# Cross-attention by batch: score groups in pairs, two masked copies around both maxima, last value rows by DMA

### Which function is being tuned?

```python
def _L0_xattn_ref(queries, keys, values, mask):      # x + this(layernorm(x), ctx, ctx, fside)
    q, k, v = queries.reshape(B, L, H, -1), keys.reshape(B, S, H, -1), values.reshape(B, S, H, -1)
    scores = jnp.einsum('blhe,bshe->bhls', q, k)
    A = jax.nn.softmax(scale * scores, axis=-1)
    A = A * mask                                      # (32, 257), after the softmax
    out = jnp.einsum('bhls,bshd->blhd', A, v)
    return jnp.transpose(out, (0, 2, 1, 3)).reshape(B, L, -1)
```

### Which lines change?

TensorE's list now goes by batch (a period): the scores of an odd step and of the even step after it, the values of two batches back, what is due of keys, queries and outputs, and then two turns. VectorE takes the older odd copy, both maxima, and the older even copy. ScalarE takes two exponentials and then the keys. The last value rows come by DMA into one partition of each group of 32, in a V_last set to zero before, and VectorE spreads and masks them in quarters in the first four periods. The constants for the later parts are made in the third period. The mask and the last rows are loaded from ScalarE's queue.

```diff
-                sp.dma_start(last_rows[:, :], ctx[:, S - 1, :]).then_inc(last_in, 16)
-                sp.dma_start(last_tiles[:, :, :], ctx.rearrange("(t j) s c -> j t s c", j=TB)[:, :, S - 1, :]).then_inc(last_in, 16)
-                sp.dma_start(fm[0:L, :], fmask).then_inc(setup_in, 16)
                 load_x(sp, 0, 1)
-                for q in range(1, HQ):
-                    sp.dma_start(fm[L * q:L * q + L, :], fmask).then_inc(mask_in, 16)
-                for k in range(1, TB // 2):
+                load_ctx(sp, 0, 1)
+                sp.wait_ge(vlast_zero, 1)
+                for q in range(HQ):
+                    sp.dma_start(V_last[L * q:L * q + 1, :, :].rearrange("p b (g c) -> p b g c", g=NQ),
+                                 ctx[:, S - 1, :].rearrange("b (g q c) -> q b g c", g=NQ, q=HQ)[q:q + 1]).then_inc(vlast_in, 16)
...
+                def turn_keys(t, j, ahead):
+                    for a, n in enumerate(ahead):
+                        tt, jj = moved(t, j + n, TB)
+                        pe.wait_ge(ctx_in[jj // 2], 16 * (tt + 1))
+                        for k in range(KT):
+                            i = pe.transpose(MISC[:, (KT * a + k) * P:(KT * a + k + 1) * P], V[:, jj, k, :], ident[:, :])
+                        i.then_inc(kt_ps, 1)
...
+                def period(t, i, fresh, final):
+                    h, p = i // HB, i % HB
+                    m = 2 * t + h
+                    scores(t, 2 * i + 1, first=fresh and i == 0)
+                    if not (final and i == NP1 - 1):
+                        scores(*moved(t, 2 * i + 2, STEPS))
+                    if not (fresh and i < 2):
+                        tt, j = moved(t, i - 2, TB)
+                        weigh_values(tt, j, first=fresh and i == 2)
+                    if p == 0:
+                        pe.wait_ge(kt_sb, HB * m + 2)
+                        if not (final and h == 1):
+                            turn_queries(*((t, 1) if h == 0 else (t + 1, 0)))
+                        turn_keys(t, i, (2,))
+                    if p == 1:
+                        pe.wait_ge(kt_sb, HB * m + 3)
+                        if not (final and h == 1):
+                            pe.wait_ge(qt_sb, m + 2)
+                            turn_keys(t, i, (2, 3))
+                        else:
+                            turn_keys(t, i, (2,))
+                    if p == 2 and not (fresh and h == 0):
+                        turn_out(*((t, 0) if h == 1 else (t - 1, 1)), final=final and h == 1)
+                    if p == 3 and not (final and h == 1):
+                        pe.wait_ge(kt_sb, HB * m + 5)
+                        if fresh and h == 0:
+                            pe.wait_ge(dve_set2, 11)
+                        else:
+                            pe.wait_ge(o_r, m)
+                        turn_keys(t, i, (2,))
+                    if not (fresh and i == 0):
+                        tt, n = moved(t, 2 * i - 1, STEPS)
+                        turn_probs(tt, n, first=fresh and i == 1)
+                    turn_probs(t, 2 * i, first=fresh and i == 0)
+                    if fresh and i == 2:
+                        constants()
+                        output_bias()
...
+                pe.wait_ge(qt_sb, 1)
+                pe.wait_ge(kt_sb, 1)
+                turn_keys(0, 1, (0,))
+                scores(0, 0, first=True)
...
+                def period(t, i, fresh, final):
+                    h, p = i // HB, i % HB
+                    more = not (final and h == 1)
+                    exponentials(t, 2 * i + 1, first=fresh)
+                    if p == 1 and not (fresh and h == 0):
+                        keep_sums(*((t, 0) if h == 1 else (t - 1, 1)))
+                    if not (final and i == NP1 - 1):
+                        exponentials(*moved(t, 2 * i + 2, STEPS), first=fresh and i < NP1 - 1)
+                    if p == 0:
+                        keep_keys(t, i, (2,))
+                        if more:
+                            keep_queries(*((t, 1) if h == 0 else (t + 1, 0)), first=fresh and h == 0)
+                    if p == 1:
+                        keep_keys(t, i, (2, 3) if more else (2,))
+                    if p == 3 and more:
+                        keep_keys(t, i, (2,))
...
+                act.dma_start(fm[0:L, :], fmask).then_inc(setup_in, 16)
+                act.dma_start(last_rows[:, :], ctx[:, S - 1, :]).then_inc(last_in, 16)
+                for q in range(1, HQ):
+                    act.dma_start(fm[L * q:L * q + L, :], fmask).then_inc(mask_in, 16)
...
+                def spread_last(c):
+                    dve.wait_ge(vlast_in, 16 * HQ)
+                    v = V_last[:, VC * c:VC * c + VC, :].rearrange("p b c -> p (b c)")
+                    dve.stream_shuffle(v, v, [0] * 32).then_inc(vlast_set, 1)
+                def mask_of_last(c):
+                    v = V_last[:, VC * c:VC * c + VC, :].rearrange("p b c -> p (b c)")
+                    dve.wait_ge(vlast_set, 2 * c + 1)
+                    dve.tensor_scalar(v, v, mask_last, None, ALU.mult).then_inc(vlast_set, 1)
+                def constants():
+                    dve.wait_ge(pe_set2, 1)
+                    dve.tensor_copy(decay[:, :, :], MISC[:, 0:L].unsqueeze(1).to_broadcast([P, HB * NQ, L])).then_inc(dve_set2, 1)
+                    dve.tensor_copy(bcol[:, :], MISC[:, 64:67]).then_inc(dve_set2, 1)
+                    dve.tensor_copy(b1c[:, :], MISC[:, 96:96 + NE * FH]).then_inc(dve_set3, 1)
+                    dve.wait_ge(pool_set3, 2)
+                    dve.tensor_copy(iota_f[:, :], iota_i[:, :]).then_inc(dve_set3, 1)
+                    dve.wait_ge(pe_set2, 2)
+                    dve.tensor_copy(out_bias[:, :], MISC[:, 128:128 + D]).then_inc(dve_set2, 1)
...
+                def period(t, i, fresh, final):
+                    h, p = i // HB, i % HB
+                    if not final and p == 0:
+                        norm_stats(t + 1, h)
+                    if not (fresh and i < 2):
+                        keep_probs(*moved(t, 2 * i - 3, STEPS), first=fresh and i < 3)
+                    maxima(t, 2 * i + 1, first=fresh and i == 0)
+                    if not final and p == 0:
+                        norm_mean(t + 1, h)
+                    if not (final and i == NP1 - 1):
+                        maxima(*moved(t, 2 * i + 2, STEPS))
+                    if not final and p == 0:
+                        norm_var(t + 1, h)
+                    if not (fresh and i == 0):
+                        keep_probs(*moved(t, 2 * i - 2, STEPS), first=fresh and i < 3)
+                    if fresh and i < 4:
+                        spread_last(i)
+                        mask_of_last(i)
+                    if fresh and i == 2:
+                        constants()
+                    if not (fresh and h == 0):
+                        before = (t, 0) if h == 1 else (t - 1, 1)
+                        if p == 1:
+                            invert(*before)
+                        if p == 2:
+                            own_outputs(*before)
+                        if i == HB - 1:
+                            turn_tile(t - 1)
+                    if not final and p == 3:
+                        normalise(t + 1, h)
...
+                dve.memset(V_last[:, :, :], 0.0).then_inc(vlast_zero, 1)
```

More of the change, by code:

```diff
@@ L57, in perceiver_layer @@
         w2_in, pool_set2, pe_set2, act_set2, dve_set2 = (sem(n) for n in ("w2_in", "pool_set2", "pe_set2", "act_set2", "dve_set2"))
-        w3_in, b1_in, pool_set3, pe_set3, dve_set3 = (sem(n) for n in ("w3_in", "b1_in", "pool_set3", "pe_set3", "dve_set3"))
+        w3_in, b1_in, pool_set3, dve_set3 = (sem(n) for n in ("w3_in", "b1_in", "pool_set3", "dve_set3"))
         W = {n: sb(f"W{n}", [P, D]) for n in "qkvo"}
@@ L132, in perceiver_layer @@
             last_rows = sb1("last_rows", [P, D])
-            last_tiles = sb1("last_tiles", [TB, T, D])
             K_last = sb1("K_last", [P, B])
-            V_last = sb1("V_last", [P, TB, T, NQ * DK])
+            V_last = sb1("V_last", [P, B, NQ * DK])
+            warm = sb1("warm", [P, 1])
             SC = [ps1(f"SC{i}", [P, 2, 512]) for i in range(2)]
@@ L147, in perceiver_layer @@
             consts = sem1("consts")
-            klast_ps, klast_sb, vlast_ps, vlast_act, vlast_dve = (sem1(n) for n in (
-                "klast_ps", "klast_sb", "vlast_ps", "vlast_act", "vlast_dve"))
+            klast_ps, klast_sb = sem1("klast_ps"), sem1("klast_sb")
+            vlast_zero, vlast_in, vlast_set = sem1("vlast_zero"), sem1("vlast_in"), sem1("vlast_set")
             kt_ps, kt_sb, kl_sb = sem1("kt_ps"), sem1("kt_sb"), sem1("kl_sb")
@@ L166, in perceiver_layer, with moved @@
             mask_last = fm[:, S - 1:S]
-            MISC2, MISC3 = ETP
+            VC = B // 4
+            NP1 = STEPS // 2
+            def moved(t, n, unit):
+                return (t, n) if 0 <= n < unit else (t + n // unit, n % unit)
             def run_tiles(steps, eng):
```

(175 more changed lines are left out.)

### Where does the old version spend its time?

The page is one execution under the profiler, slowest core; times in us unless marked ns, Lnnn a source line. Parts: engine busy times, 40 slices in busy tenths (PEclk is TensorE's granted clock), DMA queues, the critical chain, the costliest instruction groups (busy, mean ns, idle before and its releaser), DMA issues. The chain is left out here.

```text
span 1016.7 us, 25837 instructions
## 1 busy us (share of the span) xinstructions
PE 903.7 (89%) x7563; PEld 688.0 (68%) x7563; DVE 843.7 (83%) x2151; ACT 672.6 (66%) x2104; POOL 432.8 (43%) x466
## 2 busy tenths in 40 slices
PE   6999999999999999999588888887998888988883
PEld 1566666666666666666378888786887778877782
DVE  3468888888888888888588788875799999999994
ACT  2457777677777777777466666664577767777674
POOL 2011222221222212221244445443487787778786
PEclk9999999999999999999899899989999999999997
DMA  3021111111111111115000000000000000000000
GB/s 110 4 71 48 40 46 39 44 46 34 46 46 36 46 43 37 46 38 155 1 1 0 0 0 0 0 1 1 1 7 5 10 5 5 10 5 10 5 6 16
DMA packets 31948, 27.11 MB, mean 27 GB/s; under 512 B 3092, under 2 KB 31664, under 8 KB 31920
## 3 DMA queue, kind: packets, MB, share of 16 engines
q1 hardware_dynamic: 31920, 26.77, 9.1%
HBM read 24.66 MB, written 2.10 MB: 26 GB/s over the span
## 5 line engine op out<-in xcount | busy, mean ns | idle before, releaser
L528 ACT ACTIVATE E<-SC,neg_max 128x257 f32<-128x257 f32 x512 | 238.4, 471 | 117.4 <-DVE neg_max L596 114.0
L596 DVE TENSOR_REDUCE neg_max<-SC 128x2 f32<-128x514 f32 x256 | 176.2, 688 | 40.0 <-PE SC L391 34.5
L391 PE MATMUL SC<-Kt,Qbd 32*128 32x257 f32 x1024 | 187.8, 443 | 9.2 <-ACT Kt L511 7.6
L604 DVE TENSOR_TENSOR Et<-ETP,mask_T 128x512 f32<-128x512 f32 x256 | 176.3, 689 | 13.6 <-PE ETP L405 7.3
L405 PE MATMUL ETP<-ident,E 128*128 128x128 f32 x1024 | 164.8, 285 | 0.7 <-ACT E L528 0.7
L1333 PE MATMUL PO<-W,hid 128*128 128x128 f32 x1024 | 138.2, 278 | 18.7 <-ACT hid L1374 18.7
L1333 PEld LDWEIGHTS PO<-W,hid 128*128 128x128 f32 x1024 | 131.5, 192 | 29.0 <-issue 21.5
L1398 ACT ACTIVATE Y<-Z,zb,zs 128x128 f32<-128x128 f32 x256 | 111.0, 485 | 60.1 <-DVE zb L1553 60.1
L405 PEld LDWEIGHTS ETP<-ident,E 128*128 128x128 f32 x1024 | 119.5, 145 | 35.6 <-issue 28.1
L1322 PE MATMUL PH<-xT,W 128*128 128x256 f32 x512 | 135.1, 387 | 0.5 <-ACT xT L1366 0.5
L391 PEld LDWEIGHTS SC<-Kt,Qbd 32*128 32x128 f32 x1024 | 80.0, 190 | 59.1 <-issue 43.3
(11 more groups left out here) (156 smaller groups left out, 1513.0 us busy)
## 6 DMA issues: line engine op xcount, KB each, us to landing
V<-in_ctx_dram SPq DMA_DIRECT2D x64, 256.0 KB, 2.7
xh<-in_x_dram SPq DMA_DIRECT2D x32, 64.0 KB, 2.2
X<-in_x_dram SPq DMA_DIRECT2D x32, 64.0 KB
out_dram<-Xo SPq DMA_DIRECT2D x64, 32.0 KB, 1.5
W<-in_L_ffn_w_dram SPq DMA_DIRECT2D x1, 1024.0 KB
W<-in_L_ffn_w_dram SPq DMA_DIRECT2D x2, 512.0 KB
b2r<-in_L_ffn_b_dram SPq DMA_DIRECT2D x1, 512.0 KB
gr<-in_L_ffn_ln_g_dram SPq DMA_DIRECT2D x1, 512.0 KB
```

The source lines that it names most:

```text
L391: i = pe.matmul(SC[s % 2][:, u, 0:S], Qbd[r, h, j % HB, :, :].rearrange("p q l -> p (q l)"), Kt[r, j, 0:S], start=True, stop=True)
L528: i = act.activation(E[:, h, u0 + u, :], SC[s % 2][:, u, 0:S], ACT.Exp, bias=neg_max[:, s % 2, u:u + 1], accum_out=den[:, h, u0 + u:u0 + u ...
L596: dve.tensor_reduce(neg_max[:, s % 2, :], SC[s % 2][:, :, 0:S], AX.X, ALU.max, negate=True).then_inc(max_sb, 1)
L604: dve.tensor_tensor(Et[:, s % 4, :, :, :].rearrange("p u k c -> p (u k c)"), ETP[s % 2][:, :], mask_T[:, :, :, :].rearrange("p u k c -> p ...
```

### How long did it take before?

| what | value |
|---|---|
| profiled execution | 1018.38 us, span 1016.7 us |
| PE busy over the span | 903.7 us (89%) |
| DVE busy | 843.7 us (83%) |
| ACT busy | 672.6 us (66%) |
| POOL busy | 432.8 us (43%) |
| of 120 to 450 us: PE, DVE, ACT busy | 323.36, 293.17, 238.44 of 330.00 us |
| TensorE's granted clock, 120 to 450 us | 1.00 |

### What was predicted before the run?

A loop from VectorE to TensorE and back, about 3.5 us a batch, was to replace a full TensorE without gain; the start's -7 to -8 us made 1021 - 8, about 1013 us. Expected: 1012 us, 985 to 1030.

### Did it help?

Change in run time: +4.9%.

The changed kernel took 1073.45 us against 1029.48 us for the kernel before in the same comparison (medians of ten runs): a ratio of 1.0487, 95% interval 1.0439 to 1.0535. It is slower by about 5%.

The account below looks back on a forecast made before the run.

Parts of the forecast that it names:

- the small steps of the layer norm: Cross-attention loop: VectorE's layer-norm steps stand on the closed loop's path, an estimate of 0.1 us a batch.
- its term for the start: Before the loop: earlier first scores, less spreading and masking of the last value rows, plus constants: net -7 to -8 us.
- pairing the scores relieves TensorE: Cross-attention loop: two groups of scores in different row groups cut TensorE's share of a batch by some tenths of a microsecond.
- a loop through both maxima, the copy and the turn: Cross-attention loop: scores 0.70, three VectorE passes of 0.69 and turn 0.66 make 3.43 us; about 3.5 with small steps.
- the earlier first scores: Start: with the last value rows spread by DMA, scores begin at about 10 us, not 27.75: -17 us.
- the spreading of the last value rows: Start: VectorE spreads and masks in eight passes, at 1.28 us each as a bound: +10 us, about 3 hidden in gaps.
- the constants of the later parts: Start: constants made in the third period instead give back about 3 us.

### Why was the prediction wrong?

**The main cause.** The change moved the statistics of the next half tile's x from the third batch of the half tile to the first, and left the load of x where it was in the queue, behind context loads that wait for weighed values. In the steady loop of the changed kernel a load of x was issued at 304.40 us and its rows were there at 306.57 us, while VectorE had been free since 305.10 us. Its list is fixed, so the masked copies and maxima stood behind that wait: 64.3 us in 29 waits, against 3.8 us in 2 before. With the three norm steps put one period later, and nothing else, the kernel took 1005.7 us in place of 1073.45; with the steps left and the loads of x asked for earlier it took 1007.83 us, both under the 1023.46 us of the kernel before in the same comparison. Either removes the loss.

**The step that failed.** The prediction counted the small steps of the layer norm as work on the loop, an estimate of 0.1 us a batch, and put their wait for x at nothing without a reason. It counted how long the statistics take (0.29 us) and not what they wait for: in the loop of the changed kernel, from 120 to 450 us, that wait alone came to 36.8 us over 81 batches, 0.45 us a batch. The kernel before took the statistics at step 4 of a half tile, the diff takes them in its first period, and the trace before showed the rest. Its loads of x, its statistics and the time from issue to landing, 290 to 360 us:

```profile
L163 SPq DMA_DIRECT2D xh<-in_x_dram x5: 340/340/345, 296.4 to 352.3; - x5
L569 DVE BATCH_NORM_STATS2 xstat<-xh x5: 235/235/236, 302.4 to 358.3; 128x6 f32<-128x128 f32 x5
DMA to landing us min/median/max: 2.1/2.2/2.2
```

There the loads of x were issued 6.0 us ahead of the statistics (296.4 and 302.4 us), and two batches of 3.49 us are 7.0 us. A move by about two batches eats nearly the whole lead: in the changed kernel 0.7 us of it was left (304.40 and 305.10 us), and the rows need 2.1 to 2.2 us from issue to landing. The missing term was about 60 us of waits, which cost 66 to 68 us of time. The forecast of 1012 us is nearly what the kernel takes without the wait, though its term for the start was half of what the start brings.

**The loop.** The prediction said that pairing the scores relieves TensorE, but that a loop through both maxima, the copy and the turn closes at about 3.5 us, so that no time is won in the loop. The relief came: eight matmuls of scores take 0.71 us where four took 0.70, and with the wait for x gone TensorE is busy 301.03 of 330 us in place of 323.36. The period came out as forecast too: there are then 188 masked copies in 330 us, 3.51 us a batch, against 3.49 before. Each tile of eight batches ends with one turn of its outputs on VectorE; from the first and the last of these turns (15 tiles apart) the time per tile follows:

| kernel | first, last turn (us) | us per tile |
|---|---|---|
| before | 86.2, 496.6 | 27.36 |
| changed | 75.9, 549.8 | 31.59 |
| changed, statistics one period later | 70.4, 481.2 | 27.39 |
| changed, x loaded earlier | 71.1, 485.3 | 27.61 |
| changed, statistics later, copy between the maxima | 68.6, 477.8 | 27.28 |

The reason that the prediction gave for the period is not shown. With the statistics later and the even copy taken between the two maxima, which opens that loop by one maximum (0.69 us), the time fell only to 1001.82 us, 0.4%. TensorE's scores then waited for ScalarE's exponentials, 49.4 us in the stretch from 120 to 450 us against 16.7 without that edit. So the loop through both maxima doesn't set the period alone, and what else does was not tested.

**The start.** The prediction gave it -7 to -8 us: -17 for the earlier first scores, +10 less 3 that hides for the spreading of the last value rows, and about 3 for the constants of the later parts. The first scores did come at 10.42 us in place of 27.75. Without the wait for x the first tile is turned 15.8 us earlier than before (70.4 and 86.2 us), so little of those 17.3 us was given back. A mask pass took 0.75 us, where the bound was 1.28, and a spreading pass 1.34; four of each are 8.4 us, not far under the 10. So what was sized too small is mainly what hides in the gaps of the first tile, or is won elsewhere in it; no run separates the two. The start was sized at half of what it brings. Once the wait is gone it is also all that the change wins: these 15.8 us stand beside a span that is 14.5 us shorter (1002.2 and 1016.7 us).

**The sum.** Between the two turns the changed kernel needs 4.23 us more per tile, over 15 tiles 63 us, and its first turn is 10 us earlier: 53 of the 56 us between the spans (1072.5 and 1016.7 us). The waits for x grew by 64.3 - 3.8 = 60.5 us. These sums are near each other, but they don't divide the loss cleanly: a part of the waits may replace waits for scores, and behind some of the waits TensorE ran at the lower clock for a while (a granted 0.94 in the loop, 1.00 with the statistics later). Taking 55 us of waits away (64.3 to 9.2) brought 68 us (1073.45 to 1005.7). A hint at the clock's part is TensorE's busy time over the whole kernel: the same 7499 matmul instructions kept it busy for 867.4 us in the changed kernel and 850.7 us with the statistics later, 16.7 us less. No run divided the loss between the waits and the clock that fell behind them.

### What carries over to other kernels?

When a step is moved forward in an engine's fixed list, ask first what it reads and when that is issued, and only then how long it takes: a step of 0.3 us that stands ahead of the critical work can hand nearly the whole landing time of its load to everything behind it. Compare the lead of the load in the old trace with the distance of the move: what is left must cover the time from issue to landing. Here the loss could be mended from either side, at the consumer or in the order of the queue of loads, and both are a few lines.

### What did the runs show of the hardware?

TensorE's granted clock fell although the waits were short. In the changed kernel the longest wait of its values for VectorE in the loop was 1.6 us, and behind a stretch with 0.88 us of work in 2 us (306 to 308 us) it ran at the lower level for some microseconds; behind a like stretch at the next wait (0.90 us of work, 322 to 324 us) it did not. The Trainium skill, in "TensorE: Matmul & The Clock Gate" under "HAM oscillation", describes a kernel that starts cold after each wait for a load. The runs here agree in part: the clock fell behind the first of these two waits and not behind the second.

In the kernel before with the three norm steps moved to the start of each half tile the clock stood at 0.63 over 330 us in which TensorE's rows were busy for 313 us. From 303 to 384 us it stood at 0.50 without a break, with the rows busy all the time, and from 387 us at 1.00. Over that whole kernel the same 7563 matmul instructions kept TensorE busy for 1085.8 us in place of 903.7. These 182 us are most of the 218.5 us between the profiled spans (1235.2 and 1016.7 us), beside 87.3 us of waits. Why the old order didn't return to the full clock between two waits there, while the new order did, stays open.
